# One graph kernel: order of products and transposes in two edge stages, and fewer row buffers in a third

## What was changed

In `first_own_rows` TensorE issues the transposes of the pair two ahead before the products of the present pair, and not behind them. In `residual_messages` TensorE issues the product of a pair at the end of its own iteration, behind its transposes, and not in the next iteration; VectorE's bias add and ScalarE's store of it come one iteration earlier. In `sum_by_source` the rows to be added have two buffers and not four, so ScalarE's copy of a group waits until the adds of the group two before have landed.

```diff
--- before.py
+++ after.py
@@ -1131,12 +1131,12 @@
             turns(0)
             turns(2)
             for m in range(0, d.EM, 2):
+                turns(m + 4)
                 for g, b in pair(m):
                     pe.wait_ge(S("rT"), g + 1)
                     if g >= 2:
                         pe.wait_ge(S("rows_read"), g - 1)
                     rows_of(pe, psR[b], rT[g % 4], c.W0[:, 0, :], S("projected"))
-                turns(m + 4)
     S.end()
 
 
@@ -1939,9 +1939,8 @@
                 for step in (ln.recip, ln.shift):
                     for g, b in pair(m):
                         step(v, b, g)
-                next_rows(pair(m - 4))
-            for m in ((d.EM - 1) // 2 * 2 - 2, (d.EM - 1) // 2 * 2):
-                next_rows(pair(m))
+                next_rows(pair(m - 2))
+            next_rows(pair((d.EM - 1) // 2 * 2))
 
         @block.scalar
         def _(act):
@@ -1969,9 +1968,8 @@
                     act.wait_ge(S("r_turned"), g + 1)
                     done_with(act, "projected", g)
                     act.activation(hT[b][:], psM[b][:], ACT.Copy).then_inc(S("hT"), 1)
-                put(pair(m - 4))
-            for m in ((d.EM - 1) // 2 * 2 - 2, (d.EM - 1) // 2 * 2):
-                put(pair(m))
+                put(pair(m - 2))
+            put(pair((d.EM - 1) // 2 * 2))
             for b in range(2):
                 act.wait_ge(S(f"rows_out{b}"), 16 * ((d.EM + 1 - b) // 2))
             for b in range(3):
@@ -1994,22 +1992,19 @@
                 for g, b in gb:
                     pe.wait_ge(S("biased"), g + 1)
                     turn_back(pe, k4(psA[b]), biased[b], c.ident[:], S("turned"))
-            def project(gb):
-                for g, b in gb:
-                    pe.wait_ge(S("hT"), g + 1)
-                    done_with(pe, "rows", g)
-                    rows_of(pe, psR[b], hT[b], c.W5[:], S("projected"))
             sums(pair(0))
             back(pair(0))
             for m in range(0, d.EM, 2):
                 sums(pair(m + 2))
                 back(pair(m + 2))
-                project(pair(m - 2))
                 for g, b in pair(m):
                     pe.wait_ge(S("r"), g + 1)
                     done_with(pe, "hT", g)
                     turn(pe, psM[b], r[b], c.ident[:], S("r_turned"))
-            project(pair((d.EM - 1) // 2 * 2))
+                for g, b in pair(m):
+                    pe.wait_ge(S("hT"), g + 1)
+                    done_with(pe, "rows", g)
+                    rows_of(pe, psR[b], hT[b], c.W5[:], S("projected"))
     S.end()
 
 
@@ -2023,8 +2018,7 @@
         def each(n, name, shape, dt=F32):
             return [st.enter_context(nc.sbuf_tensor(f"{S.tag}_{name}{i}", shape, dt)) for i in range(n)]
         x = each(4, "x", [P, K4, D])
-        r, rT, rw = (each(2, n, [P, K4, D]) for n in ("r", "rT", "rw"))
-        rows = each(4, "rows", [P, K4, D])
+        r, rT, rw, rows = (each(2, n, [P, K4, D]) for n in ("r", "rT", "rw", "rows"))
         xn, rn, rnT, y = each(8, "xn", [P, K4, D]), each(4, "rn", [P, K4, D]), each(4, "rnT", [P, MAC]), each(4, "y", [P, K4, D])
         sbc, same = each(2, "sbc", [P, MAC]), each(2, "same", [P, K4, MAC])
         upper = st.enter_context(nc.sbuf_tensor(f"{S.tag}_upper", [P, MAC], F32))
@@ -2067,7 +2061,7 @@
                 pool.sem_inc(S("pool_pass"), 1)
                 for k in range(K4):
                     pool.indirect_dma_start(out=c.NS, out_offset=bass.IndirectOffsetOnAxis(ap=column(c.accI, g, k), axis=0),
-                                            in_=rows[g % 4][:, k, :], in_offset=None, bounds_check=d.NP + MAC - 1,
+                                            in_=rows[b][:, k, :], in_offset=None, bounds_check=d.NP + MAC - 1,
                                             oob_is_err=True, compute_op=ALU.add).then_inc(S("put"), 16)
 
             for g in range(min(4, EM)):
@@ -2227,9 +2221,9 @@
                     act.activation(rnT[j][:], flat(psN[j]), ACT.Copy).then_inc(S("rnT"), 1)
                 for g, b in edges(m):
                     act.wait_ge(S("summing"), g + 3)
-                    if g > 3:
-                        act.wait_ge(S("put"), (g - 3) * 64)
-                    act.activation(rows[g % 4][:], ps[b][:], ACT.Copy).then_inc(S("summed"), 1)
+                    if g > 1:
+                        act.wait_ge(S("put"), (g - 1) * 64)
+                    act.activation(rows[b][:], ps[b][:], ACT.Copy).then_inc(S("summed"), 1)
 
         @block.tensor
         def _(pe):
```

## The computation

```python
edge_index = jnp.stack([src, dst])          # 25000 edges, 50000 nodes, D = 128
h = relu(layernorm(x)); x = x + L0_gnn(h)   # five attention layers
h = relu(layernorm(x)); x = x + L1_gnn(h)   # attention, four heads
h = relu(layernorm(x))                      # L2: summed by source node
nbr_sum = segment_sum(h[dst], src, n)
x = x + h @ self_w + tanh(nbr_sum @ nbr_w + b)
h = relu(layernorm(x)); x = x + L3_gnn(h)   # three mean-aggregating layers
```

## Baseline

| what | value |
| --- | --- |
| median of 3 runs | 6993.89 us (6993.11 to 6998.55) |
| the profiled execution | 6993.89 us, span 6992.1 us |
| PE busy | 4869.6 us (70%) |
| DVE busy | 4432.5 us (63%) |
| ACT busy | 2922.3 us (42%) |
| POOL busy | 3815.5 us (55%) |
| mean granted TensorE clock | 0.878 of full speed |

### Its profile

The page is one execution under the profiler, slowest core; times in us unless marked ns, Lnnn a source line. Parts: engine busy times, 40 slices in busy tenths (PEclk is TensorE's granted clock), DMA queues, the critical chain, the costliest instruction groups (busy, mean ns, idle before and its releaser), DMA issues. The chain is left out here.

```text
span 6992.1 us, 99451 instructions
## 1 busy us (share of the span) xinstructions
PE 4869.6 (70%) x24601; PEld 3356.5 (48%) x24601; DVE 4432.5 (63%) x12522; ACT 2922.3 (42%) x6444; POOL 3815.5 (55%) x3694
## 2 busy tenths in 40 slices
PE   0688865685766747846634376759999978888665
PEld 0466654543435425435423376646666634444333
DVE  4455546897788778869766576646666623367443
ACT  0556654262543534625520065546666523333000
POOL 4677754573572653731556778851111167755777
PEclk9989987897988979979876588879999989999888
DMA  2356445734626528336414465656666557689544
GB/s 75 129 176 122 127 141 189 249 92 143 194 86 201 151 70 252 106 95 219 132 52 117 123 146 134 143 134 256 256 250 261 228 173 215 210 293 335 152 150 136
DMA packets 803427, 1173.45 MB, mean 168 GB/s; under 512 B 119869, under 2 KB 408909, under 8 KB 803055
## 3 DMA queue, kind: packets, MB, share of 16 engines
q1 hardware_dynamic: 410604, 699.09, 30.8%
q0 software_dynamic: 142032, 236.74, 13.6%
q10 hardware_dynamic: 250516, 234.62, 9.9%
HBM read 573.33 MB, written 604.41 MB: 168 GB/s over the span
## 5 line engine op out<-in xcount | busy, mean ns | idle before, releaser
L1370 POOL DMA_INDIRECT source_rows<-hp_table,idxE x980 | 977.1, 997 | 453.3 <-issue 297.1
L2310 POOL COPY sagen_x_kept<-sagen_rx 128x512 f32<-128x512 f32 x98 | 95.3, 1010 | 833.6 <-DVE sagen_fin L2397 815.0
L2644 DVE TENSOR_TENSOR sage_gw<-sage_ring,invdeg 128x1024 f32<-128x1024 f32 (+1 forms) x147 | 153.9, 1047 | 603.3 <-DMA sage_ring<-r_x_table,sage_srcI 309.5
L2556 POOL DMA_INDIRECT sage_ring<-hidden_table,idxS x392 | 393.9, 1005 | 189.0 <-issue 115.8
L2811 PE MATMUL sage_psO<-sage_agg,Wn 128*128 128x512 f32 x784 | 405.1, 620 | 0.0
L1554 POOL TENSOR_TENSOR msg_gw<-source_rows,alpha 128x512 f32 (+1 forms) x147 | 150.7, 1044 | 441.9 <-PE msg_psA L1807 313.6
L2069 POOL DMA_INDIRECT sum_by_src<-bysrc_rows,accI x196 | 314.3, 1604 | 80.9 <-issue 69.0
L2718 ACT ACTIVATE sage_new<-sage_psO,bcol 128x512 f32<-128x512 f32 x147 | 101.0, 687 | 603.3 <-PE sage_psO L2811 603.3
L2792 PE MATMUL sage_psA<-ident,sage_gw 128*128 128x128 f32 x980 | 164.8, 317 | 269.3 <-DVE sage_gw L2644 269.1
L2652 DVE TENSOR_TENSOR_SCAN sage_agg<-sage_carried,sage_agg,sage_psA 128x512 f32<-128x512 uint8 x245 | 302.5, 1268 | 68.7 <-PE sage_psA L2792 64.2
L1806 PE MATMUL msg_psA<-ident,msg_gw 128*128 128x128 f32 x980 | 274.4, 314 | 96.1 <-DVE msg_hw L1562 92.6
(11 more groups left out here) (421 smaller groups left out, 15070.2 us busy)
## 6 DMA issues: line engine op xcount, KB each, us to landing
hp_table<-chain_hp SPq DMA_DIRECT2D x294, 256.0 KB, 2.7
msg_hd<-hp_table SPq DMA_DIRECT2D x294, 256.0 KB, 2.9
hp_table<-msg_rows ACTq DMA_DIRECT2D x245, 256.0 KB, 5.2
r_x_table<-sagen_rx SPq DMA_DIRECT2D x98, 512.0 KB, 2.6
hidden_table<-sagen_h0row SPq DMA_DIRECT2D x98, 512.0 KB, 6.2
hidden_table<-sagen_h1row SPq DMA_DIRECT2D x98, 512.0 KB, 4.2
hidden_table<-sage_rows ACTq DMA_DIRECT2D x98, 512.0 KB, 4.7
msg_extra<-x_of_dst_T SPq DMA_DIRECT2D x147, 256.0 KB, 4.2
```

What stands on the lines that cost most here:

```text
L1370: pool.indirect_dma_start(out=rows[:, m * K4 + k, :], out_offset=None, in_=c.HP[l], in_offset=bass.IndirectOffsetOnAxis(ap=column(c.idxE, ...
L2556: pool.indirect_dma_start(out=ring[b][:, k, :], out_offset=None, in_=table, in_offset=bass.IndirectOffsetOnAxis(ap=column(srcI if s == 0 e ...
```

## Timing with the edit

Change in run time: +1.3%.

The changed kernel took 7086.75 us (median of 4, 7080.08 to 7090.39) against 6995.75 us for the kernel before: ratio 1.0129, 95% interval 1.0111 to 1.0146. The profiled execution took 7074.22 us, 80.3 us over the one before.

What follows compares the result with a forecast made beforehand. Pace was taken to be set by ScalarE in first own rows, a nearly full VectorE in residual messages and back-to-back GpSimd in sum by source. 6993.9 + 33 + 4 (sum by source 0) = 7031 us, range 7008 to 7048.

Steps and rivals of the forecast that it cites:

- forecast +33 us: First own rows: 41 us of later copies over 24 pairs, less what ScalarE's waits for its own stores absorb.
- The step by which the order costs time: First own rows: the product moves behind the transposes of the pair being normalised, so ScalarE's copy starts 1.7 us later.
- 1.7 was forecast: First own rows: ScalarE's copy of a pair's projected rows starts near 1089.0 and not at 1087.32, 1.7 us later.
- 41 us for 24 pairs: First own rows: the 1.7 us later copy, taken over 24 pairs, before any of it is absorbed.
- took 8 us off: First own rows: part of the 41 us is absorbed, as ScalarE waited 20.9 us for its own stores; 33 us counted.
- two terms: First own rows: last transposes 0.66 us from 1087.28, then half of the product 1.0 us, ahead of ScalarE's copy.
- forecast +7 us in the loop: Residual messages: the product ends about 3207.9, while the next sums could start at 3207.63; 7 us in all.
- -3 at the end: Residual messages, tail: one store and its wait leave it, so the last copy can come some 3 us earlier.
- the 0.3 us a pair: Residual messages: delay of the next sums by the moved product in each pair, 0.3 us.
- One link: Residual messages, tail: VectorE's wait for one more store behind its 5.75 us wait goes; last copy some 3 us earlier.
- forecast 0: Sum by source: ScalarE waits for adds to land, but its rows still come 8 us, at the end 5 us, early.

## Review

### Why the prediction was right in direction and too small

**The main cause.** The kernel lost 91 us, and most of it is TensorE's clock. The new order leaves TensorE, ahead of the dense product that is now on the path, only short bursts of transposes with waits between them (in first own rows one wait of 2.81 us as well). The granted clock falls there (0.77 for 1.00 over the steady part of residual messages, 0.67 for 0.80 in first own rows), and the products run wholly or mostly at 1.2 instead of 2.4 GHz: 3.16 and 3.83 us in two pairs of residual messages, for 2.02, and 3.46 us in one of first own rows, for 2.05. With transposes that nothing uses put into TensorE's holes, the changed kernel came from 1.0129 to 1.001 times the kernel before it (7009.9 us against 7003.48); the same filler in the kernel before made 0.9997. With the filler in both, the new order costs 11.3 us by the medians (7009.9 for 6998.6), and 91 us without it. The traces put 44.8 us of that in residual messages (314.4 to 269.6 us) and 24.0 us in first own rows (218.1 to 194.1 us), 68.8 us together. The rest adds up: 29.5 us for the new order in first own rows at a held clock (194.1 for 164.6), 9.8 us gained in residual messages (269.6 for 279.4), 1.6 us gained in sum by source; 68.8 + 29.5 - 9.8 - 1.6 = 86.9 us, what the three stages lost in the trace. Taken between the two kernels with the filler, the new order costs 27.6 us in first own rows (194.1 for 166.5) and gains 8.0 us in residual messages (269.6 for 277.6), which leaves 25.9 and 43.0 us for the clock: 68.9 us, the same sum.

**First own rows: forecast +33 us, measured +53.5.** The step by which the order costs time was right: the product of a pair moves behind the norms of a later pair, so ScalarE, which set the pace at 5.4 us a pair, waits for it. At full clock the pair takes 6.97 us (1098.33 to 1105.30 with the filler), 1.57 us more, where 1.7 was forecast. With the clock nearly held (0.95), the stage is 27.6 us longer than that of the kernel before with the same filler (194.1 for 166.5), somewhat under the 33 us forecast. The forecast had 41 us for 24 pairs and took 8 us off, as part of ScalarE's 20.9 us of waiting for its own stores would be absorbed; it gave no working for the 8. With the filler in both kernels those waits are 22.8 us in 17 places in the kernel before and 14.7 us in 11 in the changed one: 8.1 us less. Without the filler they go from 20.9 to 2.3 us, as ScalarE waits for the slow product instead. The list of waits there, from 1020 to 1190 us (total us, times, longest):

```profile
ACT own_rows L1116 <- PE own_psR L610: 69.2, 40, 2.8
```

The step that failed is the size of two terms, the 0.66 us of the last four transposes and the 1.0 us of half a product. They were read at full clock and kept for an order in which TensorE no longer has that clock. They measured 1.12 and about 1.7 us (half of 3.46).

**Residual messages: forecast +7 us in the loop and -3 at the end, measured +43.8 and -8.9.** Here too the step that failed is the duration of a term: the product of a pair was sized at 2.02 us, as at full clock, and took 3.16 and 3.83 us in the two pairs that were timed. With the clock held the loop is 247.8 us for 249.1 before, so the 0.3 us a pair that the order itself was to cost did not appear: VectorE waits 0.67 us ahead of its first scan; in the kernel before it waited 0.41 us there and 0.16 us for a load just ahead, and 0.66 us a pair later (3219.03), and the pairs follow in 10.23 us in both. The loop's loss is the clock's. At the end the direction was right and the gain three times as large. One link had been counted, a store and the bias add behind it; but in the kernel before TensorE's late product of the last full pair also waited 3.62 us for a bias add, then ran 3.47 us, and both stood ahead of the last transposes. From the last sum of x to the last store it is 11.7 us for 20.6. The 3.47 us are at the lower clock, where a product of the kind takes about 2 us at the higher, so some 1.5 us of the gain (an estimate, 3.47 less 2.02) hangs on the clock that fell during the wait, and the rest on the order. With the filler in both it is 11.9 us for 20.3, and the late product again runs at the lower clock behind its wait (3.63, then 3.96 us).

**Sum by source: forecast 0, measured -1.6 us.** With two row buffers, and not four, ScalarE waits 133.4 us in 23 places for adds to land, and almost none of it reaches GpSimd, which issues the gathers and adds and sets the pace: across such a wait it goes on with 0.30 us between its instructions, and over the stage its adds wait 4.8 us in 4 places for ScalarE's rows. Rows of the changed kernel, ScalarE, GpSimd across that wait, and the total of those waits:

```profile
4405.02 0.60 ACT L2226 ACTIVATE bysrc_rows<-bysrc_ps 128x512 f32<-128x512 f32 x1 [3.70 <-DMA sum_by_src<-bysrc_rows,accI]
...
4404.50 0.99 POOL L2052 DMA_INDIRECT bysrc_x<-x_table,idxD  x1 [0.30 <-issue]
4405.80 0.95 POOL L2052 DMA_INDIRECT bysrc_x<-x_table,idxD  x1 [0.30 <-ACT bysrc_rows L2226]
...
  ACT bysrc_rows L2226: 133.4, 23
```

This stage's change was not run alone; its 1.6 us are within what the stage varies by in kernels that leave it as it was (664.2 us with the change in residual messages alone, 675.1 us in the kernel before with the filler that fits the holes).

**The clock was not in the prediction at all.** The trace before held the hint: residual messages, which then lost most to the clock (44.8 us), ran at a granted clock of 1.00, and the only dense work in the sparse half of each iteration was the product that the change takes away. The Trainium skill, page "TensorE: Matmul & The Clock Gate", section "HAM oscillation — how this bites in real kernels", describes bursts of matmuls separated by waits, in which the array drops to half rate and each next burst starts cold. The traces agree in the main point, 3.16 us at the lower clock and 2.02 us at the higher for one and the same product. The section tells of one wait for data behind each burst; in residual messages it was four short bursts (0.66 us, the last 1.11) with waits of 0.83 to 1.32 us ahead of them.

### What to carry to other kernels

Before moving a matmul, look at what it does for the clock where it stands: a dense product that seems to fill an idle hole may be what keeps TensorE at full speed for the critical work behind it. Size the moved work at both clock levels: one product took 2.0 us at the higher and 3.8 us at the lower here. If a loop is caught so, a filler shorter than its holes can be tried, and the same filler in the unchanged kernel shows what it costs by itself. The one that was longer than the holes (3.7 us a pair) made residual messages 347.5 us, where it was 314.4 without a filler.

### What the runs showed of the hardware

- TensorE's granted clock fell to 0.77 in a loop in which none of its waits was over 1.7 us, and stood at 1.00 in the steady part of the kernel before, with waits of up to 1.9 us: the place of the dense work made the difference, and not a longer wait. 15 idle transposes of 0.12 us a pair, spread over four holes, brought the granted clock from 0.77 to 1.00 and took 44.8 us off the stage.
- More work did not always mean a higher clock: with 16 products of the identity a pair (3.7 us), put behind the sparse groups of transposes, the kernel before went from 1.00 to 0.91 in residual messages.
- One fp32 product of 128 columns is two matmul instructions and an fp32 transpose one: the filler of 16 products showed as 32 instructions and took 3.7 us at full clock, 16 transposes showed as 16 and took 1.91 us.
